# 67 pipelined attention bodies: a counted loop of eight bodies replaced by straight code

## What was changed

A step holds only its number `at`; `Step.turn` is gone, and what depended on the turn depends on `group = at // NB`. The bodies -2 to 64 are all written out, on every engine, and so are SyncE's weight loads. Every `wait_ge` has a constant. The `settle` increments, one before each instruction of some kinds inside the loop, are gone. Operations, operands, buffers, order and what is waited for stay as they are.

```diff
     def count(self, per, done):
 
-        fixed = per * self.at + done
-        if self.turn is None:
-            return max(fixed, 0)
-        assert fixed > 0, "the loop's first turn would wait on zero"
-        return self.turn * (NB * per) + fixed
-
-
-LOOP_FIRST, LOOP_TURNS = 2, HK - 1
+        return max(per * self.at + done, 0)
...
-        def settle(engine, settled, s):
-
-
-            if s.turn is not None:
-                engine.sem_inc(settled)
-
-        def bodies(engine, body):
-
-            for i in range(-2, LOOP_FIRST):
-                body(Step(None, i))
-            with engine.Fori(0, LOOP_TURNS) as turn:
-                for j in range(NB):
-                    body(Step(turn, LOOP_FIRST + j))
-            for i in range(LOOP_FIRST + LOOP_TURNS * NB, STEPS + 1):
-                body(Step(None, i))
+        def bodies(body):
+
+            for i in range(-2, STEPS + 1):
+                body(Step(i))
...
-            wait_weights(sp, None, 0, IN_PIECES)
-            sp.dma_start(w_raw[:, 0:REP * HID], w_o[0]).then_inc(w_loaded, 16)
-            with sp.Fori(0, LOOP_TURNS) as turn:
-
-                wait_weights(sp, turn, 0, PIECES)
-                sp.dma_start(w_raw[:], w_qkv[bass.ds(turn + 1, 1), :, :].rearrange("a p n -> (a p) n")).then_inc(w_loaded, 16)
-
-                wait_weights(sp, turn, 1, IN_PIECES)
-                sp.dma_start(w_raw[:, 0:REP * HID],
-                             w_o[bass.ds(turn + 1, 1), :, :].rearrange("a p n -> (a p) n")).then_inc(w_loaded, 16)
+            for g in range(HK):
+                if g:
+                    wait_weights(sp, g - 1, PIECES)
+                    sp.dma_start(w_raw[:], w_qkv[g]).then_inc(w_loaded, 16)
+                wait_weights(sp, g, IN_PIECES)
+                sp.dma_start(w_raw[:, 0:REP * HID], w_o[g]).then_inc(w_loaded, 16)
...
             def mask_scores(s, h):
 
                 dve.wait_ge(scores_done, s.count(REP, h + 1))
-                settle(dve, dve_settled, s)
```

More of the change, by code:

```diff
@@ L60, with __init__ @@
 class Step:
-    def __init__(self, turn, at):
-        self.turn, self.at = turn, at
+    def __init__(self, at):
+        self.at = at
     def __add__(self, n):
-        return Step(self.turn, self.at + n)
+        return Step(self.at + n)
     def __sub__(self, n):
-        return Step(self.turn, self.at - n)
+        return Step(self.at - n)
     @property
@@ L74, in batch, with group @@
         return self.at % NB
+    @property
+    def group(self):
+        return self.at // NB
     @property
@@ L81, in real @@
     def real(self):
-        return self.turn is not None or 0 <= self.at < STEPS
+        return 0 <= self.at < STEPS
     def count(self, per, done):
-        fixed = per * self.at + done
-        if self.turn is None:
-            return max(fixed, 0)
-        assert fixed > 0, "the loop's first turn would wait on zero"
-        return self.turn * (NB * per) + fixed
-LOOP_FIRST, LOOP_TURNS = 2, HK - 1
+        return max(per * self.at + done, 0)
 KV_PIECES, IN_PIECES, PIECES = CH // 2, CH // 2 + CH, CH // 2 + CH + REP
@@ L222, in program @@
         v_hi_ready = sem("v_hi_ready")
-        dve_settled, pool_settled, sp_settled = sem("dve_settled"), sem("pool_settled"), sem("sp_settled")
         v_split, k_summed, k_ready, q_ready, p_scaled = (
@@ L229, in gather_count @@
         def gather_count(s):
-            fixed = 16 * KT * (s.at // 2 + 1)
-            return fixed if s.turn is None else s.turn * (16 * KT * NB // 2) + fixed
+            return 16 * KT * (s.at // 2 + 1)
         def weight_piece(piece):
@@ L241, in weight_piece, with wait_weights @@
             return w_raw[:, 0:REP * HID].rearrange("p (h n) -> p h n", h=REP)[at], wo_hi[at], wo_lo[at]
-        def wait_weights(engine, turn, head, pieces):
+        def wait_weights(engine, group, pieces):
             for split, all_of, share in ((w_lo_dve, dve_share(PIECES), dve_share(pieces)),
@@ L247, in wait_weights, with lo_weights @@
                 if share:
[L248 to L255, removed]
+                    engine.wait_ge(split, group * all_of + share)
+        def lo_weights(engine, split, group, piece):
+            engine.wait_ge(w_hi_ready, group * PIECES + (piece + 1))
             raw, hi, lo = weight_piece(piece)
             engine.tensor_tensor(lo, raw, hi.bitcast(F32), ALU.subtract).then_inc(split, 1)
-        def settle(engine, settled, s):
-            if s.turn is not None:
-                engine.sem_inc(settled)
-        def bodies(engine, body):
-            for i in range(-2, LOOP_FIRST):
-                body(Step(None, i))
-            with engine.Fori(0, LOOP_TURNS) as turn:
-                for j in range(NB):
-                    body(Step(turn, LOOP_FIRST + j))
-            for i in range(LOOP_FIRST + LOOP_TURNS * NB, STEPS + 1):
-                body(Step(None, i))
+        def bodies(body):
+            for i in range(-2, STEPS + 1):
+                body(Step(i))
         @block.sync
@@ L325, in out_projection @@
                 if s.batch == 0:
-                    wait_weights(pe, s.turn, s.at // NB, PIECES)
+                    wait_weights(pe, s.group, PIECES)
                 for h in range(REP):
@@ L337, in kv_projection @@
                     pe.wait_ge(q_squared, (s - 1).count(1, 1))
-                if s.turn is None and s.at == NB // 2 - 1:
+                if s.at == NB // 2 - 1:
                     pe.wait_ge(x1_lo_rest, CH)
                 if s.batch == 0:
-                    wait_weights(pe, s.turn, s.at // NB, KV_PIECES)
+                    wait_weights(pe, s.group, KV_PIECES)
                 rows = slice(s.batch * P, (s.batch + 1) * P)
@@ L350, in q_projection @@
                 if s.batch == 0:
-                    wait_weights(pe, s.turn, s.at // NB, IN_PIECES)
+                    wait_weights(pe, s.group, IN_PIECES)
                 rows = slice(s.batch * P, (s.batch + 1) * P)
@@ L459, in body @@
                     kv_projection(ahead)
-                if i.turn is None and i.at == -2:
+                if i.at == -2:
                     lora_up(1)
@@ L494, in body @@
                     weigh_values(i, 4)
-            bodies(pe, body)
+            bodies(body)
         @block.scalar
@@ L552, in split_values, with split_weights @@
                 nc.scalar.activation(ot_hi[:], o_ps[:], ACT.Copy).then_inc(o_hi, 1)
-            def split_weights(turn, piece, used):
+            def split_weights(group, piece, used):
                 if used is None and piece < KV_PIECES:
@@ L558, in split_weights @@
                 else:
-                    act.wait_ge(w_loaded, turn * 32 + (16 if piece < IN_PIECES else 32))
+                    act.wait_ge(w_loaded, group * 32 + (16 if piece < IN_PIECES else 32))
                 if used is not None:
@@ L591, in body @@
                 after, ahead = i + 1, i + 2
-                in_used = i.turn is not None and i.batch == NB - 3
-                out_used = i.turn is not None and i.batch == 0
-                out_used_before = i.turn is not None and i.batch == 1
+                in_used = i.real and i.batch == NB - 3 and i.group + 1 < HK
+                out_used = 0 < i.group < HK and i.batch == 0
+                out_used_before = 0 < i.group < HK and i.batch == 1
                 if out_used_before:
-                    split_weights(i.turn + 1, 7, i - 2)
-                    split_weights(i.turn + 1, 8, i - 2)
+                    split_weights(i.group, 7, i - 2)
+                    split_weights(i.group, 8, i - 2)
                 if i.real:
@@ L611, in body @@
                 if in_used:
-                    split_weights(i.turn + 1, 0, i + 2)
-                    split_weights(i.turn + 1, 1, i + 2)
+                    split_weights(i.group + 1, 0, i + 2)
+                    split_weights(i.group + 1, 1, i + 2)
                 if out_used_before:
-                    split_weights(i.turn + 1, 9, i - 2)
+                    split_weights(i.group, 9, i - 2)
                 if after.real:
@@ L621, in body @@
                 if in_used:
-                    split_weights(i.turn + 1, 2, i + 2)
+                    split_weights(i.group + 1, 2, i + 2)
                 if i.real:
@@ L635, in body @@
                 if in_used:
-                    split_weights(i.turn + 1, 3, i + 2)
-                    split_weights(i.turn + 1, 4, i + 2)
+                    split_weights(i.group + 1, 3, i + 2)
+                    split_weights(i.group + 1, 4, i + 2)
                 if ahead.real:
@@ L642, in body @@
                 if in_used:
-                    split_weights(i.turn + 1, 5, i + 2)
+                    split_weights(i.group + 1, 5, i + 2)
                 if out_used:
-                    split_weights(i.turn + 1, 6, i - 1)
+                    split_weights(i.group, 6, i - 1)
                 if i.real:
                     split_values(i)
-                if i.turn is None and i.at == -1:
+                if i.at == -1:
```

(45 more changed lines are left out.)

## The program it belongs to

```python
x = x + lora(x, A[adapter_ids], B[adapter_ids])            # rank 16
q, k, v = x @ Wq.T, x @ Wk.T, x @ Wv.T                     # (8, 128, heads, 128)
q = rope(rmsnorm(q, q_norm_w), pos); k = rope(rmsnorm(k, k_norm_w), pos)
kc, vc = k_cache[block_table], v_cache[block_table]        # 512 cached keys per batch
k_all, v_all = concat(kc, k), concat(vc, v)                # 640 keys
probs = softmax(where(valid, q @ k_all.T * SCALE, -1e30))
x = x + (probs @ v_all) @ Wo.T
```

## The kernel as it stood

| what | us or share |
|---|---|
| time, median of 3 runs (lowest to highest) | 1211.72 (1210.53 to 1214.83) |
| span of the profiled execution | 1215.1 |
| TensorE matmuls busy | 1146.3 (94%) |
| VectorE busy | 951.9 (78%) |
| GpSimd busy | 812.7 (67%) |
| ScalarE busy | 752.6 (62%) |
| mean granted TensorE clock | 0.978 of full |
| instructions in the profile | 24071 |

### Its profile

One profiled execution on the slowest core, in us unless ns is written; L12 is line 12 of the kernel. 1 busy time (PEld: TensorE's weight loads), 2 busy tenths in 40 slices (PEclk: granted clock), 3 DMA queues, 4 the chain that ended last, 5 costly groups with the idle time before them and its releaser, 6 DMA issues.

```text
span 1215.1 us, 24071 instructions
## 1 busy us (share of the span) xinstructions
PE 1146.3 (94%) x6720; PEld 1007.0 (83%) x6720; DVE 951.9 (78%) x2676; ACT 752.6 (62%) x2144; POOL 812.7 (67%) x948
## 2 busy tenths in 40 slices
PE   4789999989998999989999899998999899999997
PEld 1678889879897888879888788887888798888986
DVE  8787787867877778777888678786787777888774
ACT  3376666756765666656766567674676656666663
POOL 7476776756876567666776567675686656777651
PEclk9699999999999999999999899999999999999999
DMA  5121110210212111120120210111121210111110
GB/s 190 49 74 36 36 64 25 79 37 27 70 36 77 30 36 53 36 89 19 36 71 27 80 36 28 61 43 65 35 71 32 76 36 23 66 36 40 40 36 26
DMA packets 18742, 61.57 MB, mean 51 GB/s; under 512 B 4896, under 2 KB 5536, under 8 KB 16672
## 3 DMA queue, kind: packets, MB, share of 16 engines
q0 software_dynamic: 12288, 33.57, 9.0%
q1 hardware_dynamic: 6304, 26.21, 6.0%
HBM read 57.67 MB, written 2.10 MB: 49 GB/s over the span
## 4 chain that ended last, share of the span: by engine, by line
PE 80%; DVE 8%; issue 5%; POOL 4%; ACT 1%; DVEq 0%; POOLq 0%; ACTq 0%
PE score_ps L387 16%; PE proj_ps L315 11%; PE proj_ps L317 11%; PE proj_ps L316 11%; PE turn_ps L401 10%; PE o_ps L315 6%; PE o_ps L316 5%; PE o_ps L317 5%; PE turn_ps L377 2%; PE score_ps L363 2%; DVE wqkv_lo L257 1%; DVE probs L717 1%; POOL kv_raw L922 1%; DVE pt_lo L706 1%; POOL wo_lo L257 1%
## 5 line engine op out<-in xcount | busy, mean ns | idle before, releaser
L922 POOL DMA_INDIRECT kv_raw<-kv,rows_now x256 | 252.2, 985 | 110.4 <-issue 49.4
L541 ACT ACTIVATE pt_hi<-turn_ps 128x512 fp32r<-128x512 f32 x320 | 188.7, 591 | 176.5 <-PE turn_ps L401 176.5
L546 ACT ACTIVATE probs<-probs,row_bias,inv_rms 128x640 f32<-128x640 f32 x256 | 234.8, 917 | 90.4 <-DVE row_bias L724 84.2
L962 POOL TENSOR_SCALAR probs<-probs,row_inv 128x640 f32<-128x640 f32 x256 | 207.2, 815 | 108.4 <-DVE row_inv L729 107.9
L706 DVE TENSOR_TENSOR pt_lo<-turn_ps,pt_hi 128x512 fp32r<-128x512 f32 x320 | 218.0, 685 | 58.2 <-ACT pt_hi L541 57.7
L717 DVE CUSTOM_DVE_ANT_0 probs<-score_ps,mask 128x640 f32<-128x640 f32 x256 | 209.8, 819 | 19.7 <-PE score_ps L387 13.1
L315 PE MATMUL proj_ps<-wqkv_hi,xt_hi 128*128 128x256 f32 (+1 forms) x512 | 182.6, 357 | 30.6 <-issue 18.0
L401 PE MATMUL turn_ps<-const,probs 128*128 128x128 f32 x1280 | 185.5, 277 | 1.5 <-POOL probs L962 1.2
L317 PE MATMUL proj_ps<-wqkv_hi,xt_lo 128*128 128x256 f32 (+1 forms) x512 | 175.9, 344 | 0.0
L316 PE MATMUL proj_ps<-wqkv_lo,xt_hi 128*128 128x256 f32 (+1 forms) x512 | 175.6, 343 | 0.0
L401 PEld LDWEIGHTS turn_ps<-const,probs 128*128 128x128 f32 x1280 | 157.0, 143 | 19.8 <-POOL probs L962 1.4
(11 more groups left out here) (102 smaller groups left out, 2414.6 us busy)
## 6 DMA issues: line engine op xcount, KB each, us to landing
w_raw<-w_qkv SPq DMA_DIRECT2D x7, 1536.0 KB, 6.6
w_raw<-w_o SPq DMA_DIRECT2D x8, 1024.0 KB, 4.8
kv_raw<-kv,rows_now POOLq DMA_INDIRECT x256
out<-acc SPq DMA_DIRECT2D x8, 256.0 KB, 2.0
probs<-x_t SPq DMA_DIRECT2D x2, 512.0 KB, 5.0
probs<-x_t SPq DMA_DIRECT2D x1, 1024.0 KB, 11.0
w_raw<-w_qkv SPq DMA_DIRECT2D x1, 1024.0 KB, 13.5
w_raw<-w_qkv SPq DMA_DIRECT2D x1, 512.0 KB, 8.1
```

What stands on the lines that cost most here:

```text
L541: nc.scalar.activation(pt_hi[:, (s.at + k) % 2, :], turn_ps[:, k % 2, :], ACT.Copy).then_inc(p_hi, 1)
L546: nc.scalar.activation(row, row, ACT.Exp, bias=row_bias[:, s.slot, h:h + 1], scale=inv_rms[:, s.slot, h:h + 1], accum_out=row_sum[:, s.slo ...
L922: nc.gpsimd.indirect_dma_start(out=kv_raw[:, s.slot, k, :], out_offset=None, in_=kv, in_offset=bass.IndirectOffsetOnAxis(ap=rows_now[:, s. ...
L962: nc.gpsimd.tensor_scalar(row, row, row_inv[:, s.slot, h:h + 1], 1.0, ALU.mult, ALU.mult).then_inc(p_scaled, 1)
```

## Measured

Faster: a run takes 3.0% less time than it did.

The changed kernel took 1176.4 us (median of 4 runs, 1174.22 to 1176.71) against 1212.5 us for the kernel before on the same chip: a ratio of 0.9703, with a 95% interval of 0.9687 to 0.972. That is 36.1 us less; the forecast was 18. The kernel before varies from run to run (1207.75 to 1216.07 us over all comparisons here), and the changed kernel's profiled execution was the fastest of its four.

A forecast was written before the change was run, and what follows sets the result against it. The prediction took TensorE as the limit, busy for 1146.3 of 1215.1 us. Only its six jump gaps counted: 1211.7 - 18.0 = 1193.7 us, predicted as 1194 us, range 1187 to 1206.

The forecast's parts named there:

- six gaps, 18.0 us, leave the path: TensorE at the jumps back between seven turns: six gaps, 18.0 us together, vanish in the straight program.
- the other engines' gaps lie beside TensorE's and add nothing: VectorE, ScalarE and GpSimd jump at about the same moment as TensorE, so their gaps add nothing.
- the increments cost the chain nothing: Extra semaphore increments on VectorE and GpSimd cost the chain nothing in a steady body; no gain counted.
- two equal steady bodies of 17.10 us: Score-pass intervals on the chain, 89.32 to 106.42 (written-out body) and 106.42 to 123.52 (inside the loop), both 17.10 us.
- register waits cost nothing: Waiting for a register's value costs the chain nothing in a steady body; no gain counted.
- straight code runs without gaps: Instruction reading: the loop already streams its code every turn, hidden by the chain's bodies; straight code reads as much, in order.
- the slower outcome that was feared: Engines outrun the straight code's stream: twelve gaps of about 3 us on the chain, about 1230 us; slower given 0.06.
- the first term: Gain from removing the jumps back: TensorE's six gaps, 18.0 us off 1211.7 us.
- the second: Gain from dropping the semaphore increments on VectorE and GpSimd: none counted.

## Review

### Why the forecast was right on the side and wrong on the size

**The main cause: the jumps back.** The change made the kernel faster mostly because no engine jumps back from the end of a turn to its start. With a loop of one turn of 56 bodies on the compute engines, which has neither their jumps nor their register waits but keeps the increments, the kernel took 1185.7 us against 1213.5, or 27.8 of about 36 us. The traces place this gain at the jumps and not at the waits: TensorE's six gaps held 18.0 us and the bodies right behind them 12.4 us more than without jumps, while steady bodies, those away from a turn's end and a change of weights, took 17.10 us with register waits and 17.09 without. The Trainium skill, "Runtime: NRT & Kernel Launch", section "Instruction fetch mechanics", says that instructions are read ahead in order only, and that a taken branch out of the range read makes the engine wait for the target's code. The traces fit: code traffic fell from 1.78 to 1.30 MB, a packet of 16 KB of TensorE's code that took 1.0 us lies inside the first gap of 3.35 us, and each jump cost TensorE 1.9 to 3.4 us. The Trainium skill, "Advanced Engine Details and Errata", section "Control Flow Timing", gives about 51 ns for a branch and 108 ns for one with a comparison; the gaps measured here are some 18 to 31 times the longer of the two. What fills a gap beside the packet was not measured by itself.

**Right: six gaps, 18.0 us, leave the path.** All six are gone from TensorE's waits.

**Missed: what a gap does to the clock.** The forecast took a gap for its own length. In the trace of the kernel before the granted clock was at half after five of six jumps, and the matmuls that follow cost another 1.7 to 3.0 us: 2.24 us of work took 3.90 us. The bodies after the jumps gained 12.4 us, two thirds of what the gaps did. The trace of the kernel before held the signs: a mean granted clock of 0.978, and behind the gap 0.21 us from one 256-column projection to the next where other bodies have 0.12. With TensorE alone in the loop, the profiled execution had gaps of 16.7 us, and the median lay 20.7 us over the changed kernel's.

**Held where it was applied: the other engines' gaps lie beside TensorE's and add nothing.** In the kernel before, TensorE waited 9.8 us in all for VectorE's split probabilities, and 10.0 us in the kernel of one turn; behind the jumps it was never idle for more than 0.15 us. But this holds only as long as TensorE stops itself. With TensorE straight and the other four engines in their loops, the kernel took 1193.6 us, 8.5 us over straight code with the same increments; that wait rose to 17.5 us, and VectorE's jump, where it was read off, held the chain for 2.77 us. What the profiled kernel before lost beyond the one with TensorE alone in a loop was clock for the most part: the bodies behind the jumps cost 12.4 us against 5.4, the gaps 18.0 against 16.7. Whether the other engines' jumps make the clock fall more often (five of six times against three of six) or this is chance was not tested; the runs with TensorE alone in the loop spread over 10 us.

**Wrong: the increments cost the chain nothing.** For VectorE's four increments a body it held (1175.7 us). It failed for GpSimd's one increment before the indirect gathers, which alone gave 1183.3 us in place of 1176.4, so 6.9 us. The forecast rested on two equal steady bodies of 17.10 us. They are equal indeed, but the cost does not stand in steady bodies: it stands in those where a group's weights change, and there GpSimd's piece is the last to come. With all increments 8.7 us were lost. Part of this is again the clock. In the profiled execution with the increments of both engines back, two bodies early in the program took 3.1 us more than in the changed kernel, with the clock at half for part of them. Of its four runs one, at a mean granted clock of 0.993, took 1181.2 us, the others, at 0.988, 1185.1 to 1185.5; the changed kernel at 0.993 took 1174.2, so at an equal mean clock 7.0 us are left. Why the clock falls there was not tested.

**Not refuted, not tested alone: register waits cost nothing.** Steady bodies bear it out (17.10 and 17.09 us), but no run has register waits without jumps, so a cost in the bodies where weights change would not have been seen apart from theirs.

**Right: straight code runs without gaps.** A steady body took 17.09 us, as in the loop, and the slower outcome that was feared, straight code outrunning its own reading with twelve gaps of 3 us (1230 us), did not come.

The sum as measured: 27.8 us for the jumps and 8.7 us for all increments make 36.5 us, where the medians differ by 36.1; the two terms meet at nearly the same program, so this tells only that the comparisons agree. The forecast had 18.0 for the first term, since it counted TensorE's gaps and not the clock behind them, and zero for the second.

### What to carry to other kernels

A jump back can cost more than the gap that the trace shows at it: look at the granted clock and the length of the matmuls behind the gap. If only TensorE's jump is taken out, look at what VectorE delivers late after its own. Equal steady bodies say that a small extra instruction is free in steady bodies only; read also the bodies where the slack is spent, here those at a change of weights. A test for the jumps is cheap: a loop of one long turn drops them and keeps the increments, but the turn's number is then a constant, so the register waits go as well; count the instructions before such a run is called a test of one thing.

### What was not expected of the hardware

- One semaphore increment between a wait and an indirect gather on GpSimd delays the gather by 0.46 us (0.35 to 0.81 us after the row numbers). The same kind of increment before VectorE's masking cost nothing that can be measured (1175.7 against 1176.4 us).
- A jump back took 1.9 to 3.4 us on TensorE with all engines in the loop, 1.5 to 3.4 us with TensorE alone in it, and 2.77 us on VectorE where it was read off the chain. TensorE's granted clock fell to half behind five of the six with all engines, not after the gap of 1.91 us; with TensorE alone in a loop it did not fall after 3.37 us but did after 2.75 us.
- At each of the six jumps one packet of 16 KB of TensorE's code took 0.9 to 1.0 us, and TensorE started 1.5 to 1.7 us after its end.
- Steady bodies took 17.09 to 17.10 us whether their waits were for a register's value, the sum of a turn's number and a constant, or for constants.
